# Block 0 of a mixture-of-experts kernel picked with one summed one-hot instead of two

## The chip, the cores and the metric

The kernel runs on one core of a Trainium2 chip. Its time is the device time of one execution in microseconds (us), the median of three runs. A separate execution was taken by the hardware profiler; its rows are shown further down. The engines of a core are TensorE (PE in the rows: matrix products; PEld: its weight loads), VectorE (DVE), ScalarE (ACT), GpSimd (POOL) and SyncE (SP, which here only issues DMAs). They run in parallel, each through its own queue in order, and wait for one another by semaphores.

## The reference

1024 tokens of 128 features go through two layers. In the first each token is projected (a base weight plus a low-rank sum over 8 adapters), a router picks its two best of 8 experts, and each expert is a two-layer network (128 to 512, ReLU, to 128) whose two results are added with the routers' weights:

```python
logits = jnp.einsum('tc,ec->te', x_flat, router_w)
top_w, top_idx = jax.lax.top_k(softmax(logits), 2)
h = relu(einsum('tc,efc->tef', x_flat, w1) + b1)
y = einsum('tef,ecf->tec', h, w2) + b2
out = einsum('tkc,tk->tc', take_along_axis(y, top_idx), top_w)
```

The second layer has a gated network per batch row and then experts that each choose their 256 best tokens. The change doesn't touch it.

## The kernel before, in words

**Sorting by expert.** The first layer computes only the chosen experts. The 2048 choices (1024 tokens, choice k = 0 or 1) are ordered by expert, and each has a slot: `posk[p, 8k + c]` is the slot of choice k of token (c, p), where `c` counts 8 chunks and `p` the 128 partitions. 128 slots in a row are a block, so there are 16 blocks (`NB`). A block may hold the end of one expert and the start of the next; each (block, expert) that is met is a pair, at most 23 of them (`NPAIR`). Pair j has expert e(j) and block j - e(j).

**Finding rows.** Two one-hots, `slot1h` (slot within its block, 128 x 128 x 16, bf16, two comparisons of 1024 elements on VectorE, against `cols0`, a table of the numbers 0 to 127 in bf16 that ScalarE wrote) and `blkv`, go through 16 small products (line 570) whose sum tells which choice lies in which slot: `sidx`, and `gidx` as the token's row. Blocks 1 to 15 are fetched with these by GpSimd's indirect gathers (line 451) from `rows0` in memory, where the projected tokens have been written, into a ring of four tiles `xs`; TensorE turns each (`turn_x`, line 589), ScalarE copies it out (`take_x`, line 921).

**Block 0** doesn't go that way, since its gather would be waited for. `pick_block(k)` on VectorE makes a float32 one-hot of 8 chunks by 128 slots (`pick0[k]`: is this choice's slot number s, for s from 0 to 127), and `pick_first` on TensorE multiplies each chunk of tokens `c_tok[:, c]` with its one-hot and sums all in one bank. This gives block 0 already turned. TensorE takes a float32 product in two passes, so that the trace counts 32 for 16 products. A choice sits in one slot only, and a token's two choices are two different slots.

**Experts of pairs.** `exi[j]`, the expert of pair j, is the number of experts whose last slot lies in a block ahead of what pair j needs. It is made on VectorE in small operations, each waiting for the one before (`link`), from `bank[0]`, the running count of choices by expert. TensorE and VectorE read it into a register for addresses (`load_expert`).

**The order from there.** VectorE copies expert weights of pair j into a ring, `take_w1(j)` (line 1192), three pairs ahead; two copies (j = 1, 2) come before the operations for `pairm`, a third after them. TensorE runs `up0` (line 600: pair 0, whose expert is 0), `turn_x(1)`, waits for `exi`, loads e(1), and then per pair j: `turn_x`, `up(j)` (line 614), `down0(j - 1)` (line 624). ScalarE does the ReLUs (lines 926, 937), VectorE adds bias and keeps rows of each pair (`keep`, lines 1208, 1214), and GpSimd scatters a block's rows when they are done (line 456). A gather b above 3 waits until `turn_x(b - 4)` is through. SyncE's loads of later weights are released by the same counter, `x_turned`.

Later lines that the rows show: 1335 and 1336, two operations of the second layer on 64 slot numbers in int16, a shift (`half`, dense) and a mask whose result is written in another order:

```python
v.tensor_scalar(half[:], posi[:], 7, None, ALU.logical_shift_right)
link(v.tensor_scalar(loc1[:].rearrange("p e c -> p c e"), posi[:].rearrange("p (c e) -> p c e", e=E), P - 1, None,
                     ALU.bitwise_and))
```

`loc1` has the trace's name `loc`; its innermost written index jumps 8 int16 numbers, 16 bytes. Line 1390 adds 512 dense float32 numbers to 512 others, line 480 is an indirect scatter of GpSimd, line 767 turns gathered rows in the second layer.

Of the kernel before, what the change touches and what calls it, by code (L numbers as in the profile page):

```python
# [24 lines left out]
P = 128  # L25
T, C = 1024, 128
NC = T // P
E = 8
# [5 lines left out]
K = 2  # L34
# [4 lines left out]
NPAIR = NB + E - 1  # L39
# [14 lines left out]
BF16 = mybir.dt.bfloat16  # L54
I32 = mybir.dt.int32
I16 = mybir.dt.int16
U32 = mybir.dt.uint32
ALU = mybir.AluOpType
ACT = mybir.ActivationFunctionType
AX = mybir.AxisListType  # L60
# [52 lines left out]
def adaln_moe(nc, xT, x, first, second, rows, w1, w2, cond_w, gate_w, v1, c1, v2, consts, out):  # L113
    with ExitStack() as ctx:
        def sb(name, shape, dt=F32):
            return ctx.enter_context(nc.sbuf_tensor(name, shape, dt))

        def sem(name):
            return ctx.enter_context(nc.semaphore(name))
# [7 lines left out]
        bank = [ctx.enter_context(nc.psum_tensor(f"bank{i}", [P, 512], F32)) for i in range(8)]  # L127
# [26 lines left out]
        def const(name):  # L154
            a, b = _AT[name]
            return cst[:, a:b]
# [5 lines left out]
        iota = sb("iota", [P, P], BF16)  # L162
# [11 lines left out]
        c_tok = sb("c_tok", [P, NC, C])  # L174
# [5 lines left out]
        sel = sb("sel", [P, K, NC, E])  # L180
        mask = sb("mask", [P, NC, E], BF16)
        cinc = sb("cinc", [P, E])
        cl = sb("cl", [P, E], I32)
        cb = sb("cb", [P, E], I32)
        passed = sb("passed", [P, E])
        pairc = sb("pairc", [P, NPAIR, E])
        pairx = sb("pairx", [P, NPAIR])
# [3 lines left out]
        exi = sb("exi", [1, NPAIR], I32)  # L191
        psel = sb("psel", [P, K, NC, E])
        posk = sb("posk", [P, K * NC], I16)
# [22 lines left out]
        got = sb("got", [P, K, NC, C])  # L216
# [2 lines left out]

        cols0 = w2_sb[:, 3 * T:4 * T].bitcast(BF16).rearrange("p (s i) -> p s i", i=K * NC)  # L220
        cols1 = xT_sb[:].bitcast(BF16).rearrange("p (s i) -> p s i", i=K * NC)
        pick0 = [got[:, k] for k in range(K)]
        zero = y0[:, 0:NC].rearrange("p c d -> p (c d)")
        yd = w2_sb[:, 2 * T:3 * T].rearrange("p (e c d) -> p e c d", e=DENSE, c=NC)
        wd = sb("wd", [P, NC, DENSE])
# [70 lines left out]
            "cr2_ready", "m1_ready", "m1s_ready", "g_ready", "gmat_ready", "logits"))  # L296
        bsc_ready, w_summed, w_eff_ready, cols_ready = (sem(n) for n in (
            "bsc_ready", "w_summed", "w_eff_ready", "cols_ready"))
        pick0_ready = [sem("pick0_ready_0"), sem("pick0_ready_1")]
        hlf1h_ready, hlfv_ready = sem("hlf1h_ready"), [sem("hlfv_ready_0"), sem("hlfv_ready_1")]  # L300
        blk1h_ready, blkv_ready = sem("blk1h_ready"), [sem("blkv_ready_0"), sem("blkv_ready_1")]
        projected, c_tok_ready, rows0_written = sem("projected"), sem("c_tok_ready"), sem("rows0_written")
# [1 line left out]
        idx_ready, exi_ready, shift_ready, exp_ready = (sem(n) for n in (  # L304
            "idx_ready", "exi_ready", "shift_ready", "exp_ready"))
# [193 lines left out]
        def _(pe):  # L499
# [27 lines left out]
            for c in range(NC):  # L527
                mm = pe.matmul(bank[4][:, E * c:E * c + E], xT_sb[:, P * c:P * c + P], gmat[:, 0, c], start=True, stop=True)
# [39 lines left out]
            for i in range(K * NC):  # L568
                pe.wait_ge(onehots, i // NC + 1)
                mm = pe.matmul(bank[1][:, 0:2 * NB], slot1h[:, :, i], blkv[:, i].rearrange("p v b -> p (v b)"),  # L570
                               start=(i == 0), stop=(i == K * NC - 1))
            mm.then_inc(slots, 1)

            def pick_first():
                for n, k in enumerate((1, 0)):
                    pe.wait_ge(pick0_ready[k], 1)
                    for c in range(NC):
                        mm = pe.matmul(bank[4][:, 0:P], c_tok[:, c], pick0[k][:, c],  # L578
                                       start=(n == 0 and c == 0), stop=(n == K - 1 and c == NC - 1))
                mm.then_inc(x_turned, 1)  # L580

            pick_first()

            def turn_x(b):
# [294 lines left out]
        def _(act):  # L879
# [140 lines left out]
            def take_yd(n):  # L1020
                _, e, q = unit[n]
                act.wait_ge(y1_sent, NH * n + NH)
                act.activation(yd[:, e - SPARSE, NH * q:NH * q + NH], bank[6 + n % 2][:, 0:NH * C], ACT.Copy).then_inc(yd_kept, 1)
# [62 lines left out]
        def _(v):  # L1086
            done = [0]

            def link(ins):

                done[0] = done[0] + 1
                ins.then_inc(dve, 1)
                v.wait_ge(dve, done[0])

            def bc(ap, dim, n):
                return ap.unsqueeze(dim).to_broadcast([*ap.shape[:dim], n, *ap.shape[dim:]])

            def int_sum(out_ap, in_ap):

                with nc.allow_low_precision(reason="integers, exact in float32"):  # L1100
                    return v.tensor_reduce(out_ap, in_ap, AX.X, ALU.add)
# [59 lines left out]
                                bc(loc[:, NC * k:NC * k + NC], 1, P), ALU.is_equal).then_inc(onehots, 1)  # L1161

            def pick_block(k):
                v.tensor_tensor(pick0[k], bc(const("iota"), 1, NC), bc(posk[:, NC * k:NC * k + NC], 2, P),
                                ALU.is_equal).then_inc(pick0_ready[k], 1)

            pick_block(1)
            v.wait_ge(slots, 1)
            int_sum(sidx[:], bank[1][:, 0:2 * NB].rearrange("p (v b) -> p b v", v=2)).then_inc(sidx_ready, 1)
            v.wait_ge(sidx_ready, 1)  # L1170
            v.tensor_scalar(gidx[:], sidx[:], T - 1, None, ALU.bitwise_and).then_inc(idx_ready, 1)  # L1171
            pick_block(0)
            link(v.tensor_copy(cinc[:], bank[0][:, 0:E]))
            link(v.tensor_scalar(cl[:], cinc[:], float(K * T - 1), None, ALU.min))
            link(v.tensor_scalar(cb[:], cl[:], 7, None, ALU.logical_shift_right))
            link(v.tensor_tensor(passed[:], cb[:], const("iota")[:, 0:E], ALU.add))
            link(v.tensor_tensor(pairc[:], bc(passed[:], 1, NPAIR), bc(const("iota")[:, 0:NPAIR], 2, E), ALU.is_lt))
            link(v.tensor_reduce(pairx[:], pairc[:], AX.X, ALU.add))
            v.tensor_copy(exi[:], pairx[0:1]).then_inc(exi_ready, 1)

            expert = {0: 0}

# [36 lines left out]
            for j in range(NPAIR):  # L1219
                n = j + WB_RING - 1  # L1220
# [261 lines left out]
```

## Time and profile before

| | |
|---|---|
| median of 3 runs | 154.57 us (154.04 to 154.68) |
| profiled execution, its own time | 153.01 us |
| its span, first to last instruction | 151.2 us |
| TensorE busy | 138.7 us, 92% of the span |
| VectorE busy | 93.9 us, 62% |
| ScalarE busy | 84.9 us, 56% |
| GpSimd busy | 61.4 us, 41% |

Times in rows are from the start of the span. The rows leave out register loads and waits, which show as idle time of an engine; where the profile names nothing that ended it, it is called "issue". The chain that ended last is followed back from the last instruction: at each step to what released it, or to the instruction before it on its engine.

### The profile page before, as it was taken

The page shows a single profiled execution, that of the slowest core. Times are in us where ns is not written, and L with a number is a line of the kernel's source. Part 1 is how long each engine was busy: PE and PEld are TensorE (multiplying, and loading weights), DVE is VectorE, ACT ScalarE, POOL GpSimd, SP SyncE. Part 2 cuts the span into 40 slices and gives each one's busy share as a digit, 9 for nine tenths or more (in the row PEclk, how much of TensorE's full clock was granted, in tenths as well). Part 3 has the DMA queues.
Part 4 walks back from the last instruction along what each step waited for, and adds up shares of the span by engine and source line. Part 5 has one row for each costly group of instructions (what it writes and reads, how often), then busy time and mean ns, then how long its engine had stood idle before and what let it go on. Part 6 is the DMA issues. An engine that isn't in the chain of part 4 may idle for free.

```text
span 151.2 us, 3667 instructions
## 1 busy us (share of the span) xinstructions
PE 138.7 (92%) x1134; PEld 121.7 (80%) x1134; DVE 93.9 (62%) x319; ACT 84.9 (56%) x259; POOL 61.4 (41%) x65
## 2 busy tenths in 40 slices
PE   7999887999999999999799997979996999999970
PEld 2676777999999999954689975748996999999960
DVE  5458946466656555450599777766452694738892
ACT  0777926777777666620367869985314355557500
POOL 5000376544477555560500000002587787777000
PEclk9999999999999999999999999999999999999999
DMA  5999613899999991113602950030021222357624
GB/s 136 359 399 312 215 36 87 328 363 395 393 391 329 286 304 52 47 39 89 208 0 99 397 205 0 0 152 2 18 57 39 55 57 57 112 178 268 204 95 139
DMA packets 12965, 26.10 MB, mean 173 GB/s; under 512 B 2082, under 2 KB 5538, under 8 KB 12562
## 3 DMA queue, kind: packets, MB, share of 16 engines
q1 hardware_dynamic: 10336, 21.54, 40.6%
q0 software_dynamic: 1760, 3.67, 8.0%
q10 hardware_dynamic: 850, 0.66, 1.3%
q8 instruction: 10, 0.16, 0.4%
q14 instruction: 9, 0.07, 0.2%
HBM read 19.92 MB, written 5.93 MB: 171 GB/s over the span
## 4 chain that ended last, share of the span: by engine, by line
PE 69%; DVE 14%; DMA 6%; issue 4%; ACT 3%; POOL 2%; DVEq 1%
PE bank L614 13%; PE bank L624 13%; PE bank L697 10%; PE bank L804 7%; PE bank L664 3%; DMA xg<-rows,idx 3%; PE bank L578 3%; PE bank L786 3%; PE bank L505 2%; PE bank L673 2%; DVE c_tok L1390 2%; PE bank L515 2%; DMA got<-picked 1%; DMA picked<-y,sidx 1%; PE bank L758 1%
## 5 line engine op out<-in xcount | busy, mean ns | idle before, releaser
L937 ACT ACTIVATE hT<-bank,w_now 128x128 f32<-128x128 f32 x88 | 25.1, 368 | 11.5 <-PE bank L614 11.5
L1017 ACT ACTIVATE h1T<-bank,c_sb 128x256 f32<-128x256 f32 x44 | 18.3, 471 | 11.9 <-PE bank L697 11.8
L451 POOL DMA_INDIRECT xs<-rows,gidx x15 | 15.0, 1002 | 24.3 <-DVE gidx L1171 14.9
L624 PE MATMUL bank<-w_sb,hT 128*128 (+1 forms) x184 | 24.4, 276 | 0.3 <-ACT hT L937 0.3
L614 PE MATMUL bank<-xg,w_now 128*128 (+1 forms) x176 | 23.4, 276 | 0.8 <-ACT xg L921 0.8
L624 PEld LDWEIGHTS bank<-w_sb,hT 128*128 128x128 f32 x184 | 22.4, 192 | 0.5 <-ACT hT L937 0.5
L614 PEld LDWEIGHTS bank<-xg,w_now 128*128 128x128 f32 x176 | 21.4, 192 | 1.1 <-issue 1.0
L456 POOL DMA_INDIRECT picked<-y,sidx x16 | 15.7, 983 | 10.4 <-DVE y L1214 9.4
L473 POOL DMA_INDIRECT xg<-rows,idx x14 | 15.4, 1098 | 5.4 <-issue 3.3
L1208 DVE TENSOR_TENSOR yt<-bank,b_sb 128x128 f32<-128x128 f32 x23 | 6.7, 292 | 13.5 <-PE bank L624 11.8
L697 PE MATMUL bank<-xgT,v_sb 128*128 128x256 f32 x56 | 14.0, 382 | 0.1
L485 POOL TENSOR_TENSOR hlfv<-hlf1h,cst 128x16 bf16<-128x16 bf16 (+1 forms) x2 | 0.9, 471 | 30.8 <-DVE hlf1h L1339 30.8
L505 PE MATMUL bank<-ones 128*128 128x512 bf16 x46 | 11.9, 412 | 1.1 <-DVE ones L1103 1.1
L1192 DVE COPY w_now<-w_sb 128x516 f32 (+1 forms) x22 | 11.2, 507 | 2.2 <-issue 1.8
L804 PEld LDWEIGHTS bank<-v_sb,h1T 128*128 128x128 f32 x96 | 11.6, 192 | 0.3
L804 PE MATMUL bank<-v_sb,h1T 128*128 128x128 f32 x96 | 11.7, 275 | 0.0
L480 POOL DMA_INDIRECT plane<-x_sb,idx x10 | 10.3, 1030 | 3.0 <-issue 2.4
L1214 DVE SCALAR_TENSOR_TENSOR y<-yt,pairm,y 128x128 f32 (+1 forms) x23 | 8.1, 351 | 5.2 <-DVE yt L1208 5.2
L786 PE MATMUL bank<-v_sb,h1T 128*128 128x128 f32 x80 | 10.6, 280 | 0.0
L697 PEld LDWEIGHTS bank<-xgT,v_sb 128*128 128x128 f32 x56 | 9.8, 190 | 1.1 <-ACT xgT L1008 0.2
L786 PEld LDWEIGHTS bank<-v_sb,h1T 128*128 128x128 f32 x80 | 9.7, 193 | 0.2
L505 PEld LDWEIGHTS bank<-ones 128*128 128x128 bf16 x46 | 4.6, 103 | 6.3 <-issue 1.1
(209 smaller groups left out, 249.8 us busy)
## 6 DMA issues: line engine op xcount, KB each, us to landing
v_sb<-in_v SPq DMA_DIRECT2D x16, 256.0 KB
cw_sb<-in_cond_w SPq DMA_DIRECT2D x8, 386.5 KB
plane<-y SPq DMA_DIRECT2D x5, 512.0 KB, 5.3
w_sb<-plane SPq DMA_DIRECT2D x10, 256.0 KB, 3.2
w_sb<-in_w SPq DMA_DIRECT2D x2, 1024.0 KB, 7.3
w_sb<-in_w SPq DMA_DIRECT2D x1, 1290.0 KB, 7.7
w_sb<-in_w SPq DMA_DIRECT2D x1, 774.0 KB, 6.0
rows<-row SPq DMA_DIRECT2D x1, 544.0 KB, 2.8
```

The source lines that it names most:

```text
L451: pool.indirect_dma_start(out=xs[:, b % RING], out_offset=None, in_=rows0, in_offset=rows_at(gidx, b)).then_inc(gathered[b % RING], 16)
L456: pool.indirect_dma_start(out=picked, out_offset=rows_at(sidx, b), in_=y0[:, b], in_offset=None).then_inc(scattered, 16)
L473: pool.indirect_dma_start(out=xg[:, i], out_offset=None, in_=rows1, in_offset=rows_at(idx1, i)).then_inc(gathered1[e], 16)
L505: pe.matmul(out_bank[:], ones[:], ones[:].unsqueeze(1).to_broadcast([P, 4, P]), start=True, stop=True)
L614: mm = pe.matmul(bank[2 + j % 2][:, P * f:P * f + P], w1_of[:, P * f:P * f + P], xsT[:, bass.ds((j - e) * P, P)], start=True, stop=True)
L624: mm = pe.matmul(bank[6 + j % 2][:, 0:C], hT[:, j % 2, P * f:P * f + P], w2_sb[:, bass.ds(e * (NF * C) + f * C, C)], start=(f == 0), stop= ...
L697: mm = pe.matmul(bank[UP_BANKS[u % 4]][:, CAP * f:CAP * f + CAP], v1_sb[:, e, P * fc:P * fc + P], rows_in, start=True, stop=True)
L786: mm = pe.matmul(bank[y_bank(n, h)][:, C * h:C * h + C], h1T[:, n % 2, f, P * h:P * h + P], v2_sb[:, e, f], start=(f == 0), stop=(f == NF ...
L804: mm = pe.matmul(bank[y_bank(n, h)][:, C * h:C * h + C], h1T[:, n % 2, f, P * h:P * h + P], v2_sb[:, e, f], start=(f == 0), stop=(f == NF ...
L937: ins = act.activation(hT[:, j % 2, P * f:P * f + P], bank[2 + j % 2][:, P * f:P * f + P], ACT.Relu, bias=w1_of[:, F + f:F + f + 1])
L1017: act.activation(h1T[:, n % 2, fc], bank[UP_BANKS[(2 * n + h) % 4]][:, CAP * f:CAP * f + CAP], ACT.Gelu, bias=c1_sb[:, e * NF + fc:e * NF ...
L1192: v.tensor_copy(w1_now[:, j % WB_RING], w1_sb[:, bass.ds(e * FW, FW)]).then_inc(w1_now_ready, 1)
```

## The change

`pick_block(k)` now compares `cols0` with `posk` and writes a bf16 one-hot `pick1h` in the layout of `slot1h` (slot outside, choice inside), both k one after the other. It lies in the bytes of `got[:, 1]`. After `sidx` and `gidx`, two new operations `pick_either(g)` add the one-hots of k = 0 and 1 for chunks 4g to 4g + 3, and write them in float32 as `pick0[:, c, s]` in `got[:, 0]`; the loop order has the chunk innermost, so that each written element is 128 float32 numbers from the last. `pick_first` has 8 products, and waits for the first add ahead of the first and the second add ahead of the fifth. The expert numbers come from three operations (a fused minimum and addition out of `bank[0]`, a comparison with the slot numbers `slotj`, an integer sum into `exi` on one partition); the sum over all partitions `pairx` and the copy `cinc` follow it. The 32-bit tiles `cl` and `cb` are gone.

```diff
--- before.py
+++ after.py
@@ -180,8 +180,6 @@
         sel = sb("sel", [P, K, NC, E])
         mask = sb("mask", [P, NC, E], BF16)
         cinc = sb("cinc", [P, E])
-        cl = sb("cl", [P, E], I32)
-        cb = sb("cb", [P, E], I32)
         passed = sb("passed", [P, E])
         pairc = sb("pairc", [P, NPAIR, E])
         pairx = sb("pairx", [P, NPAIR])
@@ -219,7 +217,8 @@
 
         cols0 = w2_sb[:, 3 * T:4 * T].bitcast(BF16).rearrange("p (s i) -> p s i", i=K * NC)
         cols1 = xT_sb[:].bitcast(BF16).rearrange("p (s i) -> p s i", i=K * NC)
-        pick0 = [got[:, k] for k in range(K)]
+        pick1h = got[:, 1].rearrange("p c d -> p (c d)").bitcast(BF16).rearrange("p (s i) -> p s i", i=K * NC)
+        pick0 = got[:, 0]
         zero = y0[:, 0:NC].rearrange("p c d -> p (c d)")
         yd = w2_sb[:, 2 * T:3 * T].rearrange("p (e c d) -> p e c d", e=DENSE, c=NC)
         wd = sb("wd", [P, NC, DENSE])
@@ -296,7 +295,7 @@
             "cr2_ready", "m1_ready", "m1s_ready", "g_ready", "gmat_ready", "logits"))
         bsc_ready, w_summed, w_eff_ready, cols_ready = (sem(n) for n in (
             "bsc_ready", "w_summed", "w_eff_ready", "cols_ready"))
-        pick0_ready = [sem("pick0_ready_0"), sem("pick0_ready_1")]
+        pick1h_ready, pick0_ready = sem("pick1h_ready"), sem("pick0_ready")
         hlf1h_ready, hlfv_ready = sem("hlf1h_ready"), [sem("hlfv_ready_0"), sem("hlfv_ready_1")]
         blk1h_ready, blkv_ready = sem("blk1h_ready"), [sem("blkv_ready_0"), sem("blkv_ready_1")]
         projected, c_tok_ready, rows0_written = sem("projected"), sem("c_tok_ready"), sem("rows0_written")
@@ -572,11 +571,9 @@
             mm.then_inc(slots, 1)
 
             def pick_first():
-                for n, k in enumerate((1, 0)):
-                    pe.wait_ge(pick0_ready[k], 1)
-                    for c in range(NC):
-                        mm = pe.matmul(bank[4][:, 0:P], c_tok[:, c], pick0[k][:, c],
-                                       start=(n == 0 and c == 0), stop=(n == K - 1 and c == NC - 1))
+                for c in range(NC):
+                    pe.wait_ge(pick0_ready, c // 4 + 1)
+                    mm = pe.matmul(bank[4][:, 0:P], c_tok[:, c], pick0[:, c], start=(c == 0), stop=(c == NC - 1))
                 mm.then_inc(x_turned, 1)
 
             pick_first()
@@ -1161,22 +1158,30 @@
                                 bc(loc[:, NC * k:NC * k + NC], 1, P), ALU.is_equal).then_inc(onehots, 1)
 
             def pick_block(k):
-                v.tensor_tensor(pick0[k], bc(const("iota"), 1, NC), bc(posk[:, NC * k:NC * k + NC], 2, P),
-                                ALU.is_equal).then_inc(pick0_ready[k], 1)
-
-            pick_block(1)
+                v.tensor_tensor(pick1h[:, :, NC * k:NC * k + NC], cols0[:, :, NC * k:NC * k + NC],
+                                bc(posk[:, NC * k:NC * k + NC], 1, P), ALU.is_equal).then_inc(pick1h_ready, 1)
+
+            def pick_either(g):
+                c0 = 4 * g
+                v.tensor_tensor(pick0[:, c0:c0 + 4].rearrange("p c s -> p s c"), pick1h[:, :, c0:c0 + 4],
+                                pick1h[:, :, NC + c0:NC + c0 + 4], ALU.add).then_inc(pick0_ready, 1)
+
+            for k in range(K):
+                pick_block(k)
             v.wait_ge(slots, 1)
             int_sum(sidx[:], bank[1][:, 0:2 * NB].rearrange("p (v b) -> p b v", v=2)).then_inc(sidx_ready, 1)
             v.wait_ge(sidx_ready, 1)
             v.tensor_scalar(gidx[:], sidx[:], T - 1, None, ALU.bitwise_and).then_inc(idx_ready, 1)
-            pick_block(0)
+            v.wait_ge(pick1h_ready, K)
+            for g in range(2):
+                pick_either(g)
+
+            slot_of = const("slotj")
+            link(v.scalar_tensor_tensor(passed[:], bank[0][:, 0:E], float(K * T - 1), slot_of[:, 0:E], ALU.min, ALU.add))
+            link(v.tensor_tensor(pairc[:], bc(passed[:], 1, NPAIR), bc(slot_of, 2, E), ALU.is_lt))
+            int_sum(exi[:], pairc[0:1]).then_inc(exi_ready, 1)
+            link(v.tensor_reduce(pairx[:], pairc[:], AX.X, ALU.add))
             link(v.tensor_copy(cinc[:], bank[0][:, 0:E]))
-            link(v.tensor_scalar(cl[:], cinc[:], float(K * T - 1), None, ALU.min))
-            link(v.tensor_scalar(cb[:], cl[:], 7, None, ALU.logical_shift_right))
-            link(v.tensor_tensor(passed[:], cb[:], const("iota")[:, 0:E], ALU.add))
-            link(v.tensor_tensor(pairc[:], bc(passed[:], 1, NPAIR), bc(const("iota")[:, 0:NPAIR], 2, E), ALU.is_lt))
-            link(v.tensor_reduce(pairx[:], pairc[:], AX.X, ALU.add))
-            v.tensor_copy(exi[:], pairx[0:1]).then_inc(exi_ready, 1)
 
             expert = {0: 0}
```

## Rows read from the trace of the kernel before

**Rows 1.** The page: span, TensorE's busy time, its granted clock in 40 slices.
```profile
span 151.2 us, 3667 instructions
...
PE 138.7 (92%) x1134; PEld 121.7 (80%) x1134; DVE 93.9 (62%) x319; ACT 84.9 (56%) x259; POOL 61.4 (41%) x65
...
PEclk9999999999999999999999999999999999999999
```

**Rows 2.** Chain that ended last, 10 to 30 us: start, us, what.
```profile
15.97 1.15 DVE got L1164
...
17.15 3.85 PE bank L578 x32
...
21.03 0.38 ACT xg L921
...
23.19 0.36 issue
23.55 1.15 PE bank L614 x8
```

**Rows 3.** VectorE's time line, 14 to 25 us: start, us, line, operation.
```profile
14.68 1.29 DVE L1160 TENSOR_TENSOR slot1h<-w_sb,loc 128x1024 bf16<-128x1024 bf16 x2
15.88 1.22 DVE L1164 TENSOR_TENSOR got<-cst,posk 128x1024 f32<-128x1024 f32 x1
17.02 0.19 DVE L1101 TENSOR_REDUCE sidx<-bank 128x16 int32<-128x32 f32 x1
...
17.32 1.22 DVE L1164 TENSOR_TENSOR got<-cst,posk 128x1024 f32<-128x1024 f32 x1
18.46 0.16 DVE L1173 COPY cinc<-bank 128x8 f32<-128x8 f32 x1
...
19.26 0.35 DVE L1177 TENSOR_TENSOR pairc<-passed,cst 128x184 f32<-128x184 f32 x1
19.65 0.34 DVE L1178 TENSOR_REDUCE pairx<-pairc 128x23 f32<-128x184 f32 x1
20.03 0.17 DVE L1179 CAST exi<-pairx 1x23 int32<-1x23 f32 x1
21.25 0.43 DVE L1192 COPY w_now<-w_sb 128x516 f32 x1 [1.05 <-issue]
...
24.50 0.43 DVE L1192 COPY w_now<-w_sb 128x516 f32 x1 [0.24 <-DVE pairm L1203]
```

**Rows 4.** TensorE's time line, 14 to 28 us, same columns.
```profile
15.51 1.19 PE L570 MATMUL bank<-blkv,slot1h 128*128 128x32 bf16 x16
17.15 3.84 PE L578 MATMUL bank<-got,c_tok 128*128 128x128 f32 x32 [0.46 <-DVE got L1164]
...
22.51 0.27 PE L589 MATMUL bank<-ident_sb,xs 128*128 128x128 f32 x1
...
27.55 0.61 PE L614 MATMUL bank<-xg,w_now 128*128 x4
```

**Rows 5.** VectorE's groups by shape: count, busy us, mean ns of one.
```profile
L1390 DVE TENSOR_TENSOR c_tok<-c_tok,w_sb 128x512 f32<-128x512 f32 x10 | 6.5, 687 | 0.3 <-DMA w_sb<-plane 0.2
...
L1336 DVE TENSOR_SCALAR loc<-posi 128x64 int16<-128x64 int16 x1 | 0.3, 305 | 0.0
...
L1335 DVE TENSOR_SCALAR half<-posi 128x64 int16<-128x64 int16 x1 | 0.2, 181 | 0.0
```

**Rows 6.** GpSimd's time line, 15 to 151 us.
```profile
17.70 1.83 POOL L451 DMA_INDIRECT xs<-rows,gidx  x1 [14.87 <-DVE gidx L1171]
19.84 0.95 POOL L451 DMA_INDIRECT xs<-rows,gidx  x1 [0.30 <-issue]
...
135.72 1.12 POOL L480 DMA_INDIRECT plane<-x_sb,idx  x1 [0.30 <-DVE x_sb L1372]
```

**Rows 7.** VectorE's time line, 119 to 151 us.
```profile
135.31 1.28 DVE L1390 TENSOR_TENSOR c_tok<-c_tok,w_sb 128x512 f32<-128x512 f32 x2
```

**Rows 8.** The tile `xs`, 17.5 to 19 us: gather 1, issue to landing.
```profile
DMA to landing us min/median/max: 3.4/3.4/3.4
```

**Rows 9.** TensorE's waits by line: total us, times, longest us.
```profile
PE bank L767 <- DMA xg<-rows,idx: 1.1, 1, 1.1
```

## The prediction

> **What bounds the kernel now.** I read the page first for its totals: a span of 151.2 us with TensorE busy 92% of it, at the full granted clock in every slice [rows 1]. Then the chain that ended last, from 10 us to 30 us, because the diff only touches the stretch at 15 to 20 us. In it the reader should see VectorE building a one-hot, then TensorE's 32 passes of `pick_first` (16 products, each in float32 two passes), then ScalarE's first turned block, `up0`, and 0.36 us of waiting for an address before `up(1)` [rows 2]. From `up(1)` on, TensorE does the pairs back to back. Nothing there waits for a clock time: gathers, scatters and late loads are all released by TensorE's or VectorE's progress. So whatever `pick_first` ends earlier or later shifts the whole remainder, one for one. Last the time lines of VectorE and TensorE at 14 to 24 us, for starts and slack [rows 3, 4].
>
> The sum is made on the profiled execution: 153.01 us, its span 151.2 plus 1.8 around it. The three timed runs have their median 1.56 us higher, at 154.57; I apply the difference to that median.
>
> **VectorE until the picks.** `pick_block(1)` started at 15.88 and took 1.22 us. In its place stand two bf16 comparisons of 1024 elements: the same reads, strides and types as `slot1h`, whose two took 1.29 us together [rows 3], so 0.685 each and 0.60 from start to start (an operation starts some 0.08 before the one in front ends). They start at 15.88 and 16.48; `sidx` then starts at 17.08, not 17.02, and still after the slot products' end at 16.70 [rows 3, 4]. All that follows on VectorE is 0.06 late, and so is gather 1: no cost by itself. `pick_either(0)` starts at 17.38, where `pick_block(0)` had started at 17.32.
>
> **The two adds: the price in dispute.** Each reads two bf16 streams of 512 elements and writes 512 float32, the inner index jumping 512 bytes at every element. The dense float32 form of 512 elements took 0.687 us, and 1024 took 1.219 [rows 3, 5]: 0.155 fixed and 1.04 ns an element. A stride in the reads is harmless in `slot1h`, where eight elements lie together. The trace has one VectorE operation that writes with a jump at each element: `loc1`, 64 elements, each 16 bytes from the last. It took 305 ns, against 181 ns for the dense shift in front of it with the same elements and type [rows 5]. Less the fixed 0.155 that is 2.3 ns an element, twice the dense float32 rate. So the bounds are: 0.42 us an add (the two-byte rate of `slot1h`, halved in elements), 0.687 (dense float32), 1.22 (two steps an element, as long as 1024), 1.35 (2.3 ns times 512, plus 0.155), and above them 2.5 (if `loc1` moved two elements a step, as a one-source operation may, a jump costs twice as much again: 4.6 ns times 512, plus 0.155). I take 1.25, by `loc1`, the only row with such a write; it is a small one, in two-byte numbers and with a nearer jump, so the dense price keeps much weight.
>
> Two rules of the Trainium skill pull apart here. SBUF — State Buffer, section "Specifications (TRN2)", says that SBUF lines are 16 bytes and that full bandwidth wants at least two hits in each; `loc1`'s row agrees, and by that rule the adds are slow. VectorE: DVE Perf Modes, section "The TRN2 errata", gives (N + 151)/0.96 ns for a float32 tensor_tensor, an estimate of 691 ns for 512 elements, and its section on mode 1× says that odd strides work in it; the dense row agrees with the figure, and by it the change would come out faster, which is the first rival.
>
> **The picks.** Of 32 passes that took 3.84 us [rows 4], one pass is 0.278 and each further one 0.115. Sixteen in a row are 2.00; the last eight alone 1.08. Before, they ended at 20.99. After, with adds of d us, the second add starts at 17.30 + d and ends at 17.30 + 2d; TensorE starts 0.05 later. For any d over 1.0 (the first four products' eight passes take 0.92 and start at 17.43 + d) the second four wait for their own add, and the end is 17.30 + 2d + 0.05 + 1.08. With d = 1.25 that is 20.93: 0.06 earlier than 20.99. Eight products fewer save 1.84 us, but TensorE starts late (18.6, not 17.15) and waits a second time. At 1.22 the gain is 0.12, at 1.28 nothing, at 1.35 a loss of 0.14.
>
> **Experts and cover.** Before, `cinc` started at 18.46 and `exi` was ready at 20.20 [rows 3]. After, the last add ends at 19.80; `passed` (0.17), `pairc` (0.35, start to start 0.39) and the integer sum (0.34) make `exi` ready near 20.65; then come `pairx` and `cinc`, both ahead of VectorE's address load, to 21.1. The load took 1.05 before `w_now` at 21.25 [rows 3]; now that copy runs 22.15 to 22.6. It is wanted by `up(1)` at 23.55 [rows 2], so 0.95 of cover is left, where 1.87 was. The third copy started 3.25 us after the first [rows 3]; it is now ready at 25.85 and wanted by `up(3)` near 27.5 [rows 4]. TensorE itself reads `exi` only behind `turn_x(1)` at 22.51 [rows 4], so the shorter sum is worth nothing, and costs nothing. If the adds were dense, `exi` would be ready at 19.5 and the cover larger.
>
> **Gather 1.** GpSimd's first gather took 1.83 us from 17.70, the second 0.95 [rows 6]: it stood until `pick_block(0)` ended at 18.54, then worked its usual time. Behind two back-to-back float32 adds of VectorE at 135.31 a scatter started at 135.72 took 1.12, so it slipped in at the end of the first add and did not wait for the second [rows 6, 7]. So it is freed at the end of `pick_either(0)`, 18.6, as before. It landed 3.4 us after its issue, near 21.1 [rows 8], and `turn_x(1)` wants it at 22.4: covered.
>
> Sum: 0.06 + 0 + 0 gives a change of about -0.1 us: 154.5 us.
>
> **The rivals.**
>
> *Dense adds (faster).* At 0.687 the first add ends at 18.07, TensorE starts at 18.11, never waits again, and the picks end at 20.11: 0.88 us earlier, 153.7 us (-0.57%). All that follows has room: gather 1, freed at 18.07 or 18.67, lands at 20.7 or 21.3, `turn_x(1)` wants it at 21.5; the first `w_now` copy ends at 21.5, wanted at 22.7. For it: the dense rows, and that no float32 write with a jump is in the trace. Against it: `loc1`. Chance 0.33; at the two-byte rate, 0.42 an add, the gain would be 1.14 (153.4), 0.03.
>
> *Strided writes dearer than two steps (slower, the other side).* The same place, `pick_either`; it decides from d = 1.28 on. At 2.5 us an add the picks end at 23.4, 2.4 us late: 157.0 us. A loss of over 0.5% needs d above 1.67. For it: `loc1`'s form may have moved two elements a step, and 512 bytes is a farther jump than 16. Against it: it takes both. Chance 0.06.
>
> *Gather 1 becomes the bound.* If with dense adds GpSimd stays locked out until VectorE's small two-input operations are over as well (19.6), it lands at 22.1, `turn_x(1)` runs then, and 0.4 us is what remains: 154.2 us. Against it: the scatter at 135.72. Chance 0.04.
>
> *The clock.* TensorE idles from 16.70 to 18.65 instead of 0.45 us. If the granted clock fell to its lower level, the eight products would take about twice their 2.0 us: some 156 us. The longest wait of a line in the trace is 1.1 us, with the clock at full all through [rows 1, 9]. Chance 0.03.
>
> *A gain that is absorbed later* by a transfer that keeps its own time: in the trace I find none. 0.04, no change.
>
> **How the numbers follow.** My case has 0.47 and 154.5 us (own range 154.1 to 154.9). About 0.5%, 0.77 us, is what a measurement of this kernel can tell from no change; the three runs of before lie 0.4% apart. The dense case, at -0.57%, comes out over that line some two times in three: 0.22; with the two-byte rate 0.03 and a little of my own case, faster has 0.27. Slower: 0.06 + 0.03 + a little, 0.10. The same: 0.63. The range goes from the dense case less some scatter, 153.3, to 155.0.
>
> **What would show it.** In the profile after: two operations of 0.685 from 15.88; two adds from 17.38, whose duration decides (1.2 to 1.35, or 0.69); a second wait of TensorE between the fourth and fifth product; the picks' end at 20.9 (or 20.1); `exi` at 20.65 with nobody waiting for it; `up(1)` at 23.5 (or 22.7). Wrong in my case would be adds near 0.69 us, or a gap that opens at `turn_x(1)` or at a `w_now` copy.

## The result, and the profile after

| | median, us | ratio to the kernel before (95% interval) |
|---|---|---|
| before, beside it | 153.99 (19 runs) | |
| after | 156.26 (19 runs) | 1.011 (1.0075 to 1.0146) |

The change made the kernel slower, by 1.1%. The profiled execution took 160.04 us (before: 153.01). The medians are over all executions and the ratio over the undisturbed ones alone, which is why the medians lie further apart (1.5%), and the profiled execution is not among the latter. Its mean granted clock of 0.945 is the lowest of 23 on record, so its span says more about the mechanism than about the typical size.

The page of the kernel after, in answer to [rows 1]: span, TensorE's busy time, its granted clock in 40 slices of 3.96 us.

```profile
span 158.2 us, 3635 instructions
...
PE 143.9 (91%) x1118; PEld 126.6 (80%) x1118; DVE 94.5 (60%) x319; ACT 85.2 (54%) x259; POOL 60.6 (38%) x65
...
PEclk9999755599999999999999999999999699999999
```

The reader should see 16 matrix instructions fewer and yet 5 us more of busy time, and in the clock row a hole from the fifth slice on and a smaller one near 124 us, where the row of before was full everywhere. The stretches (busy us of each engine, then the granted clock) place it:

```profile
core 0: us, PE busy (x) PEld busy (x) DVE busy (x) ACT busy (x) POOL busy (x), PEclk, DMA share, GB/s
16.00:20.00 4.00, 2.21 (x17) 2.11 (x16) 3.88 (x10) 2.49 (x3) 2.02 (x2) 0.72 0.43 157
20.00:24.00 4.00, 3.45 (x17) 3.19 (x16) 1.88 (x8) 0.40 (x2) 2.35 (x3) 0.50 0.16 44
24.00:28.00 4.00, 3.22 (x15) 2.83 (x15) 0.93 (x3) 1.48 (x5) 0.94 (x1) 0.50 0.11 33
28.00:32.00 4.00, 4.00 (x23) 4.00 (x22) 0.98 (x3) 2.10 (x8) 1.99 (x2) 0.57 0.74 231
32.00:36.00 4.00, 4.00 (x38) 4.00 (x37) 2.33 (x6) 3.01 (x13) 1.89 (x2) 1.00 0.97 362
```

If the clock is either full or half, 0.72 over four us puts the fall at 17.8 us, and 0.57 puts the rise at 31.4. What TensorE did then, in answer to [rows 4] (time line: start, us, line, operation, idle time before):

```profile
15.42 1.18 PE L569 MATMUL bank<-blkv,slot1h 128*128 128x32 bf16 x16
18.40 3.78 PE L576 MATMUL bank<-got,c_tok 128*128 128x128 f32 x16 [1.79 <-DVE got L1166]
...
24.57 0.42 PE L586 MATMUL bank<-ident_sb,xs 128*128 128x128 f32 x1
25.77 2.07 PE L611 MATMUL bank<-xg,w_now 128*128 x8 [0.78 <-ACT xg L918]
```

The slot products end at 16.60, the picks start at 18.40. The clock fell in that idle stretch of 1.79 us, before one pick had run. The 16 passes took 3.78 us; experiment 1 shows them at full clock, in 2.06. `turn_x(1)` took 0.42 us, not 0.27 [rows 4], and `up(1)` 2.07, not 1.15; it starts at 25.77, not 23.55 [rows 2].

VectorE's time line, in answer to [rows 3]:

```profile
15.79 1.29 DVE L1161 TENSOR_TENSOR got<-w_sb,posk 128x1024 bf16<-128x1024 bf16 x2
17.00 0.18 DVE L1098 TENSOR_REDUCE sidx<-bank 128x16 int32<-128x32 f32 x1
...
17.30 1.93 DVE L1166 TENSOR_TENSOR got<-got 128x512 f32<-128x512 bf16 x2
...
19.68 0.33 DVE L1098 TENSOR_REDUCE exi<-pairc 1x23 int32<-1x184 f32 x1
...
21.51 0.46 DVE L1197 COPY w_now<-w_sb 128x516 f32 x1 [1.05 <-issue]
```

And by shape, in answer to [rows 5] (count, busy us, mean ns of one):

```profile
L1166 DVE TENSOR_TENSOR got<-got 128x512 f32<-128x512 bf16 x2 | 1.9, 1050 | 0.0
...
L1161 DVE TENSOR_TENSOR got<-w_sb,posk 128x1024 bf16<-128x1024 bf16 x2 | 1.3, 684 | 0.0
```

The comparisons take 0.684 us as forecast. An add takes 1.05, between the dense price of 0.687 and the 1.25 that was forecast. `exi` is ready at 20.01 and the first `w_now` copy ends at 21.97; nobody waits for either. GpSimd's first gathers, in answer to [rows 6]:

```profile
17.68 1.53 POOL L450 DMA_INDIRECT xs<-rows,gidx  x1 [14.85 <-DVE gidx L1174]
19.51 0.96 POOL L450 DMA_INDIRECT xs<-rows,gidx  x1 [0.30 <-issue]
```

The first took 1.53 us, 0.57 more than the second, so it was held up until some 18.3: to the end of the first add (18.35), while the second add ran until 19.23.

### The profile page after: what moved, and what is told of

Its sections match the earlier page's. It is cut to its first block, busy times and chain, and to the rows that moved or that the text cites. A ratio compares the mean times of both kernels' runs of the same rounds, so it can differ in the third digit from the quotient of the medians.

```text
span 158.2 us, 3635 instructions
## 1 busy us (share of the span) xinstructions
PE 143.9 (91%) x1118; PEld 126.6 (80%) x1118; DVE 94.5 (60%) x319; ACT 85.2 (54%) x259; POOL 60.6 (38%) x65
## 4 chain that ended last, share of the span: by engine, by line
PE 64%; DVE 14%; DMA 8%; ACT 5%; issue 4%; POOL 2%; SPq 1%; DVEq 0%
PE bank L611 14%; PE bank L621 13%; PE bank L694 9%; PE bank L801 7%; PE bank L783 4%; PE bank L661 3%; DMA b_sb<-in_second 3%; DMA xg<-rows,idx 2%; PE bank L576 2%; PE bank L670 2%; DVE c_tok L1395 2%; PE bank L755 2%; ACT bsc L882 2%; DMA picked<-y,sidx 1%; DMA got<-picked 1%
## 5 line engine op out<-in xcount | busy, mean ns | idle before, releaser
L611 PE MATMUL bank<-xg,w_now 128*128 (+1 forms) x176 | 25.1, 289 | 0.8 <-ACT xg L918 0.8
L1014 ACT ACTIVATE h1T<-bank,c_sb 128x256 f32<-128x256 f32 x44 | 18.3, 471 | 13.6 <-PE bank L694 13.5
L621 PE MATMUL bank<-w_sb,hT 128*128 (+1 forms) x184 | 25.3, 282 | 0.3 <-ACT hT L934 0.3
L611 PEld LDWEIGHTS bank<-xg,w_now 128*128 128x128 f32 x176 | 23.1, 204 | 1.2 <-issue 1.2
L621 PEld LDWEIGHTS bank<-w_sb,hT 128*128 128x128 f32 x184 | 23.3, 199 | 0.5 <-ACT hT L934 0.5
L801 PE MATMUL bank<-v_sb,h1T 128*128 128x128 f32 x96 | 13.2, 297 | 0.0
L801 PEld LDWEIGHTS bank<-v_sb,h1T 128*128 128x128 f32 x96 | 13.0, 211 | 0.3
L783 PE MATMUL bank<-v_sb,h1T 128*128 128x128 f32 x80 | 10.6, 280 | 0.0
L1377 DVE SCALAR_TENSOR_TENSOR x_sb<-bank,xg,gb 128x128 f32<-128x128 f32 x14 | 4.7, 349 | 9.6 <-PE bank L801 9.2
L783 PEld LDWEIGHTS bank<-v_sb,h1T 128*128 128x128 f32 x80 | 9.7, 193 | 0.2
```

The lines of the kernel that those rows point to most:

```text
L611: mm = pe.matmul(bank[2 + j % 2][:, P * f:P * f + P], w1_of[:, P * f:P * f + P], xsT[:, bass.ds((j - e) * P, P)], start=True, stop=True)
L621: mm = pe.matmul(bank[6 + j % 2][:, 0:C], hT[:, j % 2, P * f:P * f + P], w2_sb[:, bass.ds(e * (NF * C) + f * C, C)], start=(f == 0), stop= ...
L783: mm = pe.matmul(bank[y_bank(n, h)][:, C * h:C * h + C], h1T[:, n % 2, f, P * h:P * h + P], v2_sb[:, e, f], start=(f == 0), stop=(f == NF ...
L801: mm = pe.matmul(bank[y_bank(n, h)][:, C * h:C * h + C], h1T[:, n % 2, f, P * h:P * h + P], v2_sb[:, e, f], start=(f == 0), stop=(f == NF ...
L1014: act.activation(h1T[:, n % 2, fc], bank[UP_BANKS[(2 * n + h) % 4]][:, CAP * f:CAP * f + CAP], ACT.Gelu, bias=c1_sb[:, e * NF + fc:e * NF ...
```

## The experiments

A good measure of this stage is the distance from the first slot product to the first `up(1)`: it leaves out what the input loads did ahead. It is 8.04 us before (15.51 to 23.55) and 10.35 in the profiled execution after (15.42 to 25.77).

**1. Filler in the gap.** Seven filler products between the slot products and the picks. `keep_warm` is a helper that the kernel has already: products of a tile of ones, 512 columns wide, whose result nobody uses. The trace shows them at line 504.

```diff
+            keep_warm(bank[3], 7)
             pick_first()
```

> The changed kernel with seven 512-column filler products on bank 3 between the slot products and the picks, some 1.5 us, so that TensorE does not stand idle while VectorE makes the adds. Theory 1 (the clock): TensorE's granted clock fell because the engine stood idle for 1.8 us ahead of the picks; with the fill it stays at full speed, the 16 passes take 2.0 us and end near 20.4, 0.6 us ahead of the kernel before: ratio to it 0.996, some 1.5% under the changed kernel. Rival (the wait itself, or something later, costs the time): the fill changes nothing, ratio about 1.01.

Measured: 153.74 us against 154.50, ratio 0.997 (0.9925 to 1.0015). Time line of TensorE, then its stretches (columns as above):

```profile
15.87 1.18 PE L569 MATMUL bank<-blkv,slot1h 128*128 128x32 bf16 x16
16.90 1.67 PE L504 MATMUL bank<-ones 128*128 128x512 bf16 x7
18.85 2.06 PE L576 MATMUL bank<-got,c_tok 128*128 128x128 f32 x16 [0.28 <-DVE got L1167]
...
23.47 1.15 PE L612 MATMUL bank<-xg,w_now 128*128 x8 [0.78 <-ACT xg L919]
```

```profile
16.00:20.00 4.00, 3.72 (x33) 2.63 (x33) 3.91 (x9) 2.94 (x3) 1.57 (x2) 1.00 0.57 183
20.00:24.00 4.00, 2.67 (x22) 2.28 (x21) 2.00 (x7) 1.81 (x6) 3.08 (x4) 1.00 0.18 51
```

0.28 us of idle time are left, the clock is 1.00, and the same 16 passes take 2.06 us. The distance is 7.60: 0.44 us shorter than before (0.6 was expected). So the fewer products do save time in this stage, and the clock takes it back with interest. For the kernel as a whole, against the one before, the interval includes no change at all. The mean granted clock tells the changed kernel from the other two: 0.945 to 0.986 in its 23 executions, 0.986 to 1.000 in 12 with the filler, ten of them at 0.996 or more, and 0.986 to 1.000 in the 17 of the kernel before beside them. Only a profile shows where the clock was low; the mean alone does not, and a fall in the last 3 us of the span, when TensorE has nothing left to do, lowers the mean of some profiles and costs nothing.

**2. The idle stretch without the change.** The kernel before, with all picks held until both one-hots are there:

```diff
+                pe.wait_ge(pick0_ready[1], 1)
+                pe.wait_ge(pick0_ready[0], 1)
                 for n, k in enumerate((1, 0)):
-                    pe.wait_ge(pick0_ready[k], 1)
```

> The kernel before with one edit: all 16 products of pick_first wait until both one-hots are there, so that TensorE stands idle from 16.7 to 18.6 us as in the changed kernel, with none of the changed VectorE work. Theory 1: the clock falls in this one too, and it is slower by the 1.44 us of the late start and by 1.5 to 4 us more for the clock: ratio 1.02 to 1.035. Rival (idle time alone does not do it, it takes the lower density of work of the changed kernel as well): the clock stays, ratio 1.009.

Measured: ratio 1.0175 (1.0075 to 1.0275), a little under the range that was expected; clock 0.975 to 0.989 in six executions. TensorE:

```profile
16.39 1.19 PE L570 MATMUL bank<-blkv,slot1h 128*128 128x32 bf16 x16
19.56 5.44 PE L579 MATMUL bank<-got,c_tok 128*128 128x128 f32 x32 [1.99 <-DVE got L1165]
...
27.56 1.15 PE L615 MATMUL bank<-xg,w_now 128*128 x8 [0.78 <-ACT xg L922]
```

The old VectorE work and an idle stretch of 1.99 us are enough: 32 passes take 5.44 us, not 3.84, and the distance is 11.17. So the rival, that it takes the changed work as well, is out.

**3. The same with the filler.**

> The kernel before with its 16 products held until both one-hots are there, as before_hold, and the seven filler products in the gap. Theory 1: the clock stays, and what is left is the 1.44 us of the late start, ratio 1.009; before_hold less this one is the price of the clock alone, 1.3 us or more. Rival (the late start itself triggers something dear later): as before_hold, 1.0175.

Measured: ratio 1.0126 (1.0032 to 1.0219). TensorE, and below it the page's clock row (40 slices of 4.04 us):

```profile
21.53 1.19 PE L570 MATMUL bank<-blkv,slot1h 128*128 128x32 bf16 x16
...
24.71 3.81 PE L579 MATMUL bank<-got,c_tok 128*128 128x128 f32 x32 [0.47 <-DVE got L1166]
```

```profile
PEclk9999999999999999999999999999999689999999
```

`up(1)` follows at 31.08, a distance of 9.55. That is 1.51 above the kernel before, as the late start of 1.44 predicts, and the 1.62 between this run and the last is the clock's price in this stage. The ratios agree in direction; their intervals overlap. The clock is full at the picks and falls only in the second layer, behind a wait of 1.95 us for a gather (126.4 us). So that later fall is not a mark of the changed kernel: it is in this profile and in before_hold's as well as in the first of the changed kernel and in its control's, and waits of 1.8 to 1.9 us at the same place left the clock full in fill7, fill7_again and quarter_adds. What decides there is open.

In the profiled executions of this run, of the control below and of old_experts, TensorE's products from 3.9 to 18 us took up to twice as long, with the granted clock at 1.00, so that the slot products began at 21.4 to 21.5. The distance doesn't contain that, and its cause is open.

**4. The changed kernel again, as a control.**

> The changed kernel unedited, beside the next three on one chip, as their control. Theory 1 (the clock falls in the idle stretch ahead of the picks) expects a mean granted clock under 0.99 in every execution and a ratio to the kernel before of 1.01; no other theory differs.

Measured: ratio 1.0196 (1.0091 to 1.030), clock 0.967 to 0.984 in five executions. TensorE, then its stretches:

```profile
21.41 1.18 PE L569 MATMUL bank<-blkv,slot1h 128*128 128x32 bf16 x16
24.39 3.45 PE L576 MATMUL bank<-got,c_tok 128*128 128x128 f32 x16 [1.79 <-DVE got L1166]
...
30.40 1.15 PE L611 MATMUL bank<-xg,w_now 128*128 x8 [0.78 <-ACT xg L918]
```

```profile
20.00:24.00 4.00, 2.48 (x23) 1.51 (x20) 3.93 (x9) 3.73 (x7) 0.33 (x1) 0.99 0.85 239
24.00:28.00 4.00, 3.45 (x16) 3.26 (x16) 2.79 (x8) 0.62 (x2) 3.10 (x3) 0.58 0.16 44
```

By the same working as above the clock fell at 23.9, again in the idle stretch, and rose at 27.4: the low stretch was 3.4 us, against 13.6 in the first profile. The distance was 8.99. That is 1.39 above fill7, and 0.95 above before: 0.6% of the time, for a short fall.

**5. The old experts.** The seven operations put back, without and with the filler:

```diff
-            link(v.scalar_tensor_tensor(passed[:], bank[0][:, 0:E], float(K * T - 1), slot_of[:, 0:E], ALU.min, ALU.add))
...
-            int_sum(exi[:], pairc[0:1]).then_inc(exi_ready, 1)
+            link(v.tensor_copy(cinc[:], bank[0][:, 0:E]))
+            link(v.tensor_scalar(cl[:], cinc[:], float(K * T - 1), None, ALU.min))
+            link(v.tensor_scalar(cb[:], cl[:], 7, None, ALU.logical_shift_right))
...
+            v.tensor_copy(exi[:], pairx[0:1]).then_inc(exi_ready, 1)
```

> The changed kernel with the seven operations for the pairs' experts put back. All theories that keep the experts off the path: the same time as the changed kernel (ratio to the kernel before 1.01), exi ready 0.7 us later than in it, still with nobody waiting. Rival (the order of the small operations matters): a change of 0.3 us or more of the first up(1) after the picks.

> The changed kernel with the seven operations for the experts put back and the seven filler products. With the clock held, the experts' part shows by itself. Theory: off the path, so the same as fill7, ratio 0.997 and clock 1.0. Rival (old_experts at 1.03 was a loss by the experts' operations): well above 1.00 with the clock at 1.0.

Measured: without the filler a ratio of 1.0325 (1.0232 to 1.0417) from four executions, higher than expected; its distance is 8.99, the same as the control's, and the intervals of the two overlap. With the filler four executions gave no ratio; two were at 153.71 and 153.91 us, two at 156.28 and 160.64. Its profile (VectorE, then TensorE):

```profile
20.73 0.17 DVE L1188 CAST exi<-pairx 1x23 int32<-1x23 f32 x1
```

```profile
15.43 1.18 PE L571 MATMUL bank<-blkv,slot1h 128*128 128x32 bf16 x16
...
23.04 1.15 PE L614 MATMUL bank<-xg,w_now 128*128 x8 [0.78 <-ACT xg L921]
```

`exi` comes at 20.90, some 0.9 us later than in the changed kernel, and the distance is 7.61 against 7.60. The experts' part is worth nothing either way in this stage. The 1.03 goes with the clock: two of the three executions without a profile had a mean of 0.967 and took 158.47 and 158.77 us, and the changed kernel's own executions at 0.966 or 0.967 took 158.36 to 159.15. The ratio of the changed kernel rests on executions at 0.981 and above, that of this one on executions at 0.956 to 0.967. Where in those the clock was low, no profile shows, so this is likely and not shown.

**6. Turned loops: dense writes, jumping reads.**

```diff
-                v.tensor_tensor(pick0[:, c0:c0 + 4].rearrange("p c s -> p s c"), pick1h[:, :, c0:c0 + 4],
-                                pick1h[:, :, NC + c0:NC + c0 + 4], ALU.add).then_inc(pick0_ready, 1)
+                v.tensor_tensor(pick0[:, c0:c0 + 4], pick1h[:, :, c0:c0 + 4].rearrange("p s c -> p c s"),
+                                pick1h[:, :, NC + c0:NC + c0 + 4].rearrange("p s c -> p c s"), ALU.add).then_inc(pick0_ready, 1)
```

> The changed kernel with the loop order of the two adds turned: writes dense, reads with a jump of 32 bytes at each element. If the writes' jump is what makes an add take 1.05 us, it falls to 0.69 us, and the picks start 0.36 us earlier (18.04). If any jump costs, on reads as well, it stays near 1.05 or more. If GpSimd's gather beside it is the cause, it stays at 1.05 too. Theory 1 expects the clock to fall in this one as well, since 1.4 us of idle time are left, or to fall in a part of the executions; ratio to the kernel before 1.00 to 1.01.

```profile
L1166 DVE TENSOR_TENSOR got<-got 128x512 f32<-128x512 bf16 x2 | 2.1, 1077 | 0.0
```

1.077 us: no gain, so a jump of 32 bytes at each element costs as much on the reads. The idle stretch was 1.82 us, the clock fell in the profile (16 passes in 3.57 us), and its mean was 0.964 to 0.982 in the four executions; ratio 1.025 (1.0127 to 1.0372), above what was expected.

**7. Dense on both sides of VectorE.** The add stores in its own order, and TensorE's moving operand jumps instead (filler in):

```diff
-        pick0 = got[:, 0]
+        pick0 = got[:, 0].rearrange("p c d -> p (c d)").rearrange("p (g s c) -> p g s c", g=2, c=4)
...
-                    mm = pe.matmul(bank[4][:, 0:P], c_tok[:, c], pick0[:, c], start=(c == 0), stop=(c == NC - 1))
+                    mm = pe.matmul(bank[4][:, 0:P], c_tok[:, c], pick0[:, c // 4, :, c % 4], start=(c == 0), stop=(c == NC - 1))
```

> The changed kernel with the adds' result stored in the order in which they write it (slot outside, chunk innermost), so that the writes are dense and the reads as in the changed kernel, while TensorE reads its moving operand with a jump of 16 bytes; and the seven filler products. If the writes' jump makes the add 1.05 us, it is 0.69 here; if the reads (four bf16 together, then a jump of 32 bytes) cost as much, it stays near 1.05. A jump in the moving operand may make the products dearer: 16 passes of 2.06 us, or up to twice that. Ratio 0.994 if both come out well.

VectorE by shape, then TensorE's time line:

```profile
L1167 DVE TENSOR_TENSOR got<-got 128x512 f32<-128x512 bf16 x2 | 1.3, 684 | 0.0
```

```profile
18.31 3.87 PE L576 MATMUL bank<-got,c_tok 128*128 128x128 f32 x16
...
24.74 1.15 PE L612 MATMUL bank<-xg,w_now 128*128 x8 [0.78 <-ACT xg L919]
```

With dense writes, and the reads as in the changed kernel, the add takes 0.684 us: the whole excess of 0.37 us came from the writes' jump. But the 16 passes take 3.87 us at full clock (1.00 from 18.3 to 22.2 us), since the moving operand now jumps 16 bytes an element. The distance is 9.05, the ratio 1.0099 (1.0037 to 1.0161), where 0.994 was hoped for.

**8. Other gaps.** Three filler products; four adds of two chunks without and with five fillers; and the seven once more.

```diff
-            for g in range(2):
+            for g in range(4):
                 pick_either(g)
```

> The changed kernel with three filler products right behind the slot products, so that some 1.1 us of idle time are left ahead of the picks, where fill7 leaves 0.3 and the changed kernel 1.8. Theory 1: less idle time, so that the clock falls in few executions or none; ratio 0.997 to 1.005. If the clock still falls in all of them, 1.01.

> Four adds of two chunks each and no filler: TensorE idles some 1.35 us, not 1.8. If this is little enough, the clock stays at full speed and the ratio is 0.995; if the clock falls as in the changed kernel, 1.005 to 1.01.

> The changed kernel with four adds of two chunks each instead of two of four, and five filler products. If an add costs 0.155 us and 1.75 ns an element, one of 256 elements takes 0.60 us, the first is there at 17.9 and TensorE starts 0.45 us earlier; the products then keep pace with the adds, 0.52 us each two, and end near 20.2, 0.2 us ahead of fill7: ratio 0.995. Rival: short adds are dearer than that, and the picks end at 20.4 or later.

> The changed kernel with seven filler products, again, for a tighter interval. Theory 1: picks end 0.4 us ahead of the kernel before, clock at full speed, ratio 0.997. Rival (the gain is given back later by something else): ratio 1.000 with up(1) 0.4 us ahead.

TensorE with three fillers, with four adds and no filler, and with four adds and five fillers:

```profile
18.40 2.05 PE L576 MATMUL bank<-got,c_tok 128*128 128x128 f32 x16 [1.14 <-DVE got L1167]
...
23.01 1.15 PE L612 MATMUL bank<-xg,w_now 128*128 x8 [0.78 <-ACT xg L919]
```

```profile
18.05 3.48 PE L576 MATMUL bank<-got,c_tok 128*128 128x128 f32 x16 [1.36 <-DVE got L1166]
...
24.09 1.15 PE L611 MATMUL bank<-xg,w_now 128*128 x8 [0.77 <-ACT xg L918]
```

```profile
16.15 1.20 PE L569 MATMUL bank<-blkv,slot1h 128*128 128x32 bf16 x16
...
18.69 2.11 PE L576 MATMUL bank<-got,c_tok 128*128 128x128 f32 x16 [0.25 <-DVE got L1167]
...
23.36 1.15 PE L612 MATMUL bank<-xg,w_now 128*128 x8 [0.78 <-ACT xg L919]
```

Three fillers leave 1.14 us idle: two executions of four stayed at a mean clock of 0.997, two had 0.984 and 0.986, which may be falls at the picks but no profile shows it; ratio 1.0032 (0.9978 to 1.0086), distance 7.59 in the profile, whose clock held at the picks. Four adds leave 1.36 us: in the profile the passes took 3.48 us and the distance was 8.59. The mean clock was 0.963 to 0.986 in all four executions, and there is no ratio: the profiled one took 154.31 us, the others 157.97 or more. So shortening the gap by a quarter didn't save it. A 256-element add took 624 ns (VectorE of quarter_fill5, by shape):

```profile
L1167 DVE TENSOR_TENSOR got<-got 128x256 f32<-128x256 bf16 x4 | 2.0, 624 | 0.0
```

With fillers the distance is 7.21, the shortest of all, 0.83 us under the kernel before.

Even so the whole kernel doesn't show it: quarter_fill5 has 1.0013 (0.9975 to 1.005), where 0.995 was expected, and fill7 again 0.9993 (0.9935 to 1.0051) with `up(1)` 0.4 us ahead, as its rival had it. The lead is there until the second layer: the first `turn_xg` starts 0.29 us earlier in fill7_again's profile (111.37 against 111.66). Then TensorE waits for a gather (us in total, times, longest), as in [rows 9]; fill7_again and fill3:

```profile
PE bank L765 <- DMA xg<-rows,idx: 1.8, 1, 1.8
```

```profile
PE bank L765 <- DMA xg<-rows,idx: 0.6, 1, 0.6
```

It was 1.1 before, 1.8 and 0.6 here, which is as large as the lead; it was 1.8 in both profiles of fill7, and there is one profile of the kernel before, so whether this is scatter or belongs to the version isn't shown. None of the versions beats the kernel before clear of it.

## Why the prediction was wrong

**The bound and its chain** held up to the second layer: from the start of `up(1)` to the first `turn_xg` took 88.1 us before and 88.0 to 88.6 in every profile in which the clock was full between them, wherever `up(1)` started. Behind that it isn't one for one: the rest, to the start of the last products, took 31.9 us before and 32.5 to 33.5 in the other profiles whose clock held there. So a gain of some tenths can be lost, as the rival of a gain absorbed later has it, though what absorbs it isn't shown.

**The comparisons** (two of 0.685, `sidx` 0.06 later): 0.684. `sidx` starts 0.40 us after the slot products' end, where it had been 0.32: 0.08 later. Right.

**The adds**: the forecast took 1.25 us by one row of 64 int16 elements; 1.05 was measured, 1.75 ns an element instead of 1.04. The direction was right, the size 0.2 too large an add. By the prediction's own reckoning 1.05 puts the picks' end at 20.5, a gain of 0.4 to 0.5, and with the clock held the stage was 0.44 us shorter. This term was mis-sized, on the safe side: it makes the kernel faster, not slower, and isn't why the forecast failed. SBUF — State Buffer in the Trainium skill, section "Specifications (TRN2)", asks for two hits in each 16-byte line. Experiments 6 and 7 agree (1.077 and 1.050 with a jump on one side, 0.684 with no jump from element to element on either). The figure that the prediction worked out from VectorE: DVE Perf Modes in the Trainium skill, section "The TRN2 errata", was an estimate of 691 ns; the dense adds of experiment 7 agree (684), those of the changed kernel don't (1050).

**The second wait** of TensorE between the fourth and fifth product didn't come, though by the prediction's rule it should have for any add over 1.0 us: the two adds took 1.93 us together, not 2.10, so that the second was ready 0.88 us after the first, and four products take 0.92.

**The experts, the copies, gather 1**: off the path, as forecast. TensorE's idle time ahead of `up(1)` was 0.78 us in all the profiles shown (0.77 in one), it waited nowhere for gather 1, and in fill7 the first copy was there at 22.44, 1.03 us ahead of `up(1)`.

**The clock** is the step that failed. The prediction put TensorE's idle time at 1.95 us, priced it as a late start alone, and put the clock at nothing in its sum. It gave the fall a chance of 0.03, because the longest wait in the trace, 1.1 us, had left the clock full. But 1.8 us is more than any wait of that trace, so its rows could not vouch for it and gave no ground for so small a chance. What came instead is a clock at half speed from within the idle stretch on, for 3.4 us or more, which cost this stage 1.39 us in the control's profile and more in the first. Experiments 1 to 3 show the mechanism: the idle stretch lowers the clock with the change and without, and filler in the stretch keeps it up. TensorE: Matmul & The Clock Gate in the Trainium skill, Part 1, ties the clock to how busy the engine has been of late, at 1.2 or 2.4 GHz; the passes of 3.45 to 3.78 us against 2.06 agree.

The size that went with this rival, "some 156 us", is what was measured (156.26), but in part by luck. It took the products at twice their 2.0 us and the start as late as its own 1.25 us adds make it, which is a stage some 1.9 us longer; the stage was 0.95 longer with a short fall, and 2.31 in the first profile.

So the account is: 0.44 us gained by fewer products, 1.39 lost to the clock in this stage in a short fall. That makes 0.95 us, 0.6%, of the 1.1% measured (0.75 to 1.46). The rest is open. Longer or second falls do cost time, but the ratio hardly rests on them: the 11 executions of the changed kernel that it is taken over have mean clocks of 0.981 to 0.986, where a short fall of 3.4 us would by itself make 0.989 (an estimate from its length and the span) and the two falls of the control's profile made 0.979. Of all 23 executions, 13 were at 0.981 or above, three at 0.976 to 0.978 and seven at 0.967 or below.

## What to carry to other kernels

Where an edit makes TensorE start later, the idle stretch has to be compared with the longest one that the trace shows at full clock; if it is longer, the trace can't rule a fall out, and a fall costs what follows, not only the wait. Work saved on TensorE ahead of such a stretch is only worth having if the stretch is filled. And a cheaper number format for an intermediate buys little if the step back to float32 must jump at each element, on VectorE or in TensorE's moving operand.

## What the runs showed of the hardware

- A VectorE add of 512 elements with a float32 result: 0.684 us dense, 1.050 with each write 512 bytes from the last, 1.077 with each read 32 bytes from the last.
- A float32 moving operand with a jump of 16 bytes an element: 16 passes in 3.87 us at full clock, against 2.06 dense.
- Idle stretches of TensorE ahead of the picks and the clock after them, in the profiles: 0.25 to 0.47 us (full), 1.14 (full in its one profile), 1.36, 1.8 and 2.0 (half, in all six profiles). But waits of 1.8 to 1.9 us in the second layer left the clock full in three profiles, and waits of 1.6 to 1.95 us there were followed by a fall in four, so the length of a stretch alone doesn't decide.
- GpSimd's gather, beside two back-to-back VectorE adds, got in at the end of the first (17.68 + 1.53 = 19.21, less the usual 0.96 is 18.25; the first add ended at 18.35, the second at 19.23).
